# A rank-two matrix update as one product with the rows p and w on two partitions each, in a graph network kernel on eight cores

### What is the reference?

```python
def _L1_gnn_ref(features, A, W1, b1, W2, b2):
    deg = jnp.sum(A, axis=0) + jnp.sum(A, axis=1) - jnp.diagonal(A)
    d_inv_sqrt = jnp.where(deg > 0, jax.lax.rsqrt(deg), 0.0)
    L = jnp.diag(deg) - A
    L_norm = d_inv_sqrt[:, None] * L * d_inv_sqrt[None, :]
    _, U = jnp.linalg.eigh(L_norm)
    agg = jnp.einsum('mn,bnd->bmd', U.T, features)
    h = jax.nn.relu(agg @ W1 + b1)
    out = h @ W2 + b2
    return jnp.einsum('nm,bmd->bnd', U, out)
...
x = _layernorm(x + _L0_gnn_ref(x, adj, ...), axis=-1)
x = _layernorm(x + _L1_gnn_ref(x, adj, ...), axis=-1)
x = _layernorm(x + _L2_gnn_ref(x, ..., adj, ...), axis=-1)
x = _layernorm(x + _L3_gnn_ref(x, adj, ...), axis=-1)
```

### What was edited?

The product of p and w takes one matmul in place of two. A tile h_pairs holds, for each of two alternating steps, two 128-partition operands that are zero but for two rows: side 0 has p on partition 0 and w on partition 32, side 1 has w on partition 0 and p on partition 32. One product of side 0 and side 1 then is p by w plus w by p. GpSimd writes p for side 0 as before, ScalarE writes p for side 1 in a new operation behind its copy of the row, and VectorE writes w twice, the copy for side 0 first. TensorE waits for all of them. The tile is cleared once at the start, and two pairs of semaphores for square roots are merged into one pair.

```diff
-        reflectors, h_rows_sb = sb("reflectors", [P, 4, 2, P + TRACKED]), sb("h_rows_sb", [P, 10, P + TRACKED])
+        reflectors, h_rows_sb = sb("reflectors", [P, 4, 2, P + TRACKED]), sb("h_rows_sb", [P, 6, P + TRACKED])
+        h_pairs = sb("h_pairs", [P, 4, P + TRACKED])
...
-        def h_operand(n, h):
-            return h_rows_sb[:, 2 * n + h % 2, :]
...
-        def p_row(h):
+        def h_pair(h, side):
+            return h_pairs[:, 2 * side + h % 2, :]
+
+        def p_row(h, side):
+            return h_pair(h, side)[32 * side:32 * side + 1, :]
+
+        def w_row(h, side):
+            return h_pair(h, side)[32 - 32 * side:33 - 32 * side, :]
+
+        def a_row(h):
             return h_row(1, h)
...
                 k, n = h + 1, tracked_until(h + 1)
-                p, w = h_operand(1, h), h_operand(2, h)
                 pe.wait_ge(s["h_p"], h + 1)
+                pe.wait_ge(s["h_p_turned"], h + 1)
                 pe.wait_ge(s["h_w"], h + 1)
-                mm(h_mat[:, k:n], p[:, 0:P], w[:, k:n], start=False, stop=True, skip_group_check=True)
-                mm(h_mat[:, k:P], w[:, 0:P], p[:, k:P], start=False, stop=True, skip_group_check=True).then_inc(s["h_rank"], 1)
+                mm(h_mat[:, k:n], h_pair(h, 0)[:, 0:P], h_pair(h, 1)[:, k:n], start=False, stop=True,
+                   skip_group_check=True).then_inc(s["h_rank"], 1)
...
                 act.wait_ge(s["h_rows"], h + 1)
                 f(a_row(h)[:, k:n], h_a[:, k:n], ACT.Copy).then_inc(s["h_a_row"], 1)
+                act.wait_ge(s["h_pv"], h + 1)
+                f(p_row(h, 1)[:, k:P], pv(h)[:, k:P], ACT.Copy, scale=before(h, SIGMA)).then_inc(s["h_p_turned"], 1)
...
-                    pool.tensor_tensor(p_row(h)[:, k:P], pv(h)[:, k:P], before(h, SIGMA).broadcast_to([1, P - k]), ALU.mult)\
+                    pool.tensor_tensor(p_row(h, 0)[:, k:P], pv(h)[:, k:P], before(h, SIGMA).broadcast_to([1, P - k]), ALU.mult)\
                         .then_inc(s["h_p"], 1)
...
-                stt(w_row(h)[:, k:wide], raw(h)[:, k:wide], scalar(h, MIXED), z_row(h)[:, k:wide], ALU.mult, ALU.subtract).then_inc(s["h_w"], 1)
+                stt(w_row(h, 0)[:, k:P], raw(h)[:, k:P], scalar(h, MIXED), z_row(h)[:, k:P], ALU.mult, ALU.subtract)
+                stt(w_row(h, 1)[:, k:wide], raw(h)[:, k:wide], scalar(h, MIXED), z_row(h)[:, k:wide], ALU.mult, ALU.subtract)\
+                    .then_inc(s["h_w"], 1)
...
+            dve.memset(h_pairs[:, :, :], 0.0)
```

More of the change, by code:

```diff
@@ L299, in pv, with z_row @@
             return h_row(0, h)
-        def p_row(h):
+        def h_pair(h, side):
[5 more added lines that the diff above has]
+        def a_row(h):
             return h_row(1, h)
-        def w_row(h):
+        def z_row(h):
             return h_row(2, h)
[L307 to L311, removed]
         scratch, act_scratch = tmp[0:1, 0:P], tmp[0:1, P:2 * P]
@@ L393, in graph_layers @@
             l0_relu l0_out l0_out_sb l0_out_read l0_norm l0_turned x_ready x_second ln_var ln_std ln_scale
-            deg_in deg_std bn_var bn_std x_first j_w j_w_sb j_vw j_off j_d j_osq j_dif j_dsq j_sign j_sum j_hyp
+            root_in root_out x_first j_w j_w_sb j_vw j_off j_d j_osq j_dif j_dsq j_sign j_sum j_hyp
             j_den j_inverse j_t j_root j_b j_bt j_x j_y j_v1 j_y_sb j_v1_sb j_y2 j_y2_sb j_p1 j_f j_f_sb j_v
             j_vt j_v_sb j_vt_sb j_vv j_m h_copied h_ct h_col h_a_row h_rows h_c h_sum h_lead h_norm h_rv h_scale
-            h_p h_pv h_pv_kept h_w h_rank h_kept0 h_kept1 h_kept2 h_kept3 pool_chain basis_pe basis_turned_sb
+            h_p h_p_turned h_pv h_pv_kept h_w h_rank h_kept0 h_kept1 h_kept2 h_kept3 pool_chain basis_pe basis_turned_sb
             basis_z_sb basis_n_sb h_z image_pe e_signs signs_dve l1_agg l1_agg_sb l1_hid l1_hid_kept
@@ L1234, in degrees @@
             def degrees():
-                act.wait_ge(s["deg_in"], 1)
-                f(sc[:, 2:4], sc[:, 2:4], ACT.Sqrt).then_inc(s["deg_std"], 1)
+                act.wait_ge(s["root_in"], 1)
+                f(sc[:, 2:4], sc[:, 2:4], ACT.Sqrt).then_inc(s["root_out"], 1)
             def edge_columns(k, to):
@@ L1298, in l0_root @@
             def l0_root(k, n):
-                act.wait_ge(s["bn_var"], 1 if k == 0 else 2)
-                f(sc[:, 27 + k:27 + k + n], sc[:, 27 + k:27 + k + n], ACT.Sqrt).then_inc(s["bn_std"], 1)
+                act.wait_ge(s["root_in"], 2 if k == 0 else 3)
+                f(sc[:, 27 + k:27 + k + n], sc[:, 27 + k:27 + k + n], ACT.Sqrt).then_inc(s["root_out"], 1)
             def l0_relu(n):
@@ L1960, in graph_matrices @@
                 link(ts(POS, DEG, 0.0, None, ALU.is_gt))
-                ts(DINV, DEG, 1e-30, None, ALU.max).then_inc(s["deg_in"], 1)
+                ts(DINV, DEG, 1e-30, None, ALU.max).then_inc(s["root_in"], 1)
                 dve.wait_ge(s["edge_cols"], 2)
@@ L1966, in graph_matrices @@
                 stt(rank[:, 0, :], s_col[:, 0:EC], -float(E), con[:, C_KEY:C_KEY + EC], ALU.mult, ALU.add).then_inc(s["edge_cols"], 1)
-                dve.wait_ge(s["deg_std"], 1)
+                dve.wait_ge(s["root_out"], 1)
                 link(dve.reciprocal(sc[:, 2:4], sc[:, 2:4]))
@@ L2045, in l0_moments @@
                     link(tt(mean_var[:, 0:1], mean_var[:, 0:1], v_cols[:, VR_B2:VR_B2 + 1], ALU.add))
-                ts(sc[:, 27 + k:27 + k + n], mean_var[:, 1::2], EPS, None, ALU.add).then_inc(s["bn_var"], 1)
+                ts(sc[:, 27 + k:27 + k + n], mean_var[:, 1::2], EPS, None, ALU.add).then_inc(s["root_in"], 1)
             def l0_factors(k, n, col, g, be):
                 mean, std, scale = sc[:, 12:12 + 2 * n:2], sc[:, 27 + k:27 + k + n], bn[:, col:col + 2 * n:2]
-                dve.wait_ge(s["bn_std"], 1 if k == 0 else 2)
+                dve.wait_ge(s["root_out"], 2 if k == 0 else 3)
                 link(dve.reciprocal(std, std))
```

### Where does the old version spend its time?

The page is one execution under the profiler, slowest core; times in us unless marked ns, Lnnn a source line. Parts: engine busy times, 40 slices in busy tenths (PEclk is TensorE's granted clock), DMA queues, the critical chain, the costliest instruction groups (busy, mean ns, idle before and its releaser), DMA issues.

```text
span 424.4 us, 8389 instructions; the slowest of 8 cores (420.0 to 424.4 us)
## 1 busy us (share of the span) xinstructions
PE 352.8 (83%) x2088; PEld 275.0 (65%) x2088; DVE 320.4 (75%) x1412; ACT 279.2 (66%) x980; POOL 164.5 (39%) x602
## 2 busy tenths in 40 slices
PE   0597798888988977958788988898799989989993
PEld 0386676666767766737465765666677849758892
DVE  3768899989999997995778788789766666444655
ACT  0845677778777776755887787876456441576774
POOL 0045655666665666552545455455400000001200
PEclk9999999999999999987999999999999999999999
DMA  7993000000000000000000000000000000000001
GB/s 125 277 253 95 2 2 2 2 2 2 2 0 3 2 2 2 2 0 2 1 0 4 0 3 0 1 2 2 1 2 0 2 0 2 1 2 0 0 2 49
DMA packets 6911, 9.02 MB, mean 21 GB/s; under 512 B 672, under 2 KB 3664, under 8 KB 6864
## 3 DMA queue, kind: packets, MB, share of 16 engines
q1 hardware_dynamic: 6626, 8.35, 7.0%
q10 hardware_dynamic: 238, 0.16, 1.0%
HBM read 7.93 MB, written 0.52 MB: 20 GB/s over the span
## 4 chain that ended last, share of the span: by engine, by line
PE 40%; DVE 28%; ACT 12%; issue 11%; POOL 6%; DMA 2%; DVEq 0%; ACTq 0%; POOLq 0%
PE bank L1152 6%; PE bank L1160 3%; DVE h_rows_sb L2185 2%; DVE h_rows_sb L2212 2%; PE bank L697 2%; DVE reflectors L2207 2%; DMA e_int<-in_L_gnn_src 2%; DVE tmp L2181 2%; PE bank L676 2%; PE bank L549 2%; PE bank L945 1%; DVE hv L2202 1%; DVE reflectors L2178 1%; ACT h_rows_sb L1449 1%; PE bank L698 1%
## 5 line engine op out<-in xcount | busy, mean ns | idle before, releaser
L676 PE MATMUL bank<-a_sb,pair 128*128 128x161 f32 (+62 forms) x126 | 29.3, 315 | 13.7 <-ACT a_sb L1441 13.3
L1904 POOL COPY hid_t<-feat_t 128x128 f32<-128x128 f32 (+1 forms) x10 | 4.3, 463 | 91.1 <-DVE feat_t L2543 91.1
L666 PEld LDWEIGHTS bank<-hv,reflectors 128*128 128x128 f32 x124 | 21.5, 196 | 26.3 <-DVE reflectors L2178 17.6
L697 PE MATMUL bank<-h_rows_sb 128*128 128x161 f32 (+62 forms) x126 | 29.5, 317 | 5.8 <-DVE h_rows_sb L2185 5.7
L676 PEld LDWEIGHTS bank<-a_sb,pair 128*128 128x128 f32 x126 | 20.6, 200 | 20.8 <-ACT pair L1428 17.4
L549 PE MATMUL bank<-at,w_t 128*128 128x512 f32 x64 | 32.8, 595 | 0.0
L1702 ACT ACTIVATE hid_t<-bank,gate_b 128x128 f32<-128x128 f32 (+3 forms) x72 | 26.2, 424 | 6.9 <-PE bank L1160 4.0
L1768 POOL TENSOR_TENSOR hv<-reflectors,hv 1x1 f32<-1x1 f32 x63 | 11.4, 180 | 43.5 <-DVE hv L2208 43.5
L1757 POOL TENSOR_SCALAR hv<-hv,reflectors 1x1 f32<-1x1 f32 x63 | 16.1, 256 | 29.2 <-DVE reflectors L2178 25.7
L1449 ACT ACTIVATE h_rows_sb<-bank 1x161 f32<-1x161 f32 (+62 forms) x63 | 16.2, 257 | 15.6 <-PE bank L676 13.6
L2174 DVE SCALAR_TENSOR_TENSOR h_rows_sb<-h_rows_sb,hv,bank 1x161 f32<-1x161 f32 (+62 forms) x63 | 20.1, 318 | 6.5 <-ACT h_rows_sb L1449 4.9
(11 more groups left out here) (412 smaller groups left out, 1162.7 us busy)
## 6 DMA issues: line engine op xcount, KB each, us to landing
out<-x SPq DMA_DIRECT2D x2, 256.0 KB, 2.3
con<-in_constants SPq DMA_DIRECT2D x1, 483.5 KB, 3.7
w_nat<-in_L_gnn_W SPq DMA_DIRECT2D x2, 128.0 KB, 8.8
e_int<-in_L_gnn_src ACTq DMA_DIRECT2D x1, 128.0 KB
l_w<-in_L_gnn_W SPq DMA_DIRECT2D x2, 64.0 KB
wg<-in_L_gnn_Wg SPq DMA_DIRECT2D x2, 64.0 KB
adj_n<-in_adj SPq DMA_DIRECT2D x1, 64.0 KB, 4.9
x<-in_x SPq DMA_DIRECT2D x4, 0.5 KB, 11.9
```

Source lines behind the costliest of these rows:

```text
L666: mm(h_ct, raw_operand(h), factor_operand(h), start=True, stop=True).then_inc(s["h_ct"], 1)
L676: mm(bank[5][:, k:n], pair[:, h:h + 2 * P - 1:2], a_sb[:, k:n], start=True, stop=True).then_inc(s["h_rows"], 1)
L697: mm(h_mat[:, k:n], p[:, 0:P], w[:, k:n], start=False, stop=True, skip_group_check=True)
```

### How fast was the old version?

| | |
|---|---|
| median of 3 runs | 427.77 us (426.48 to 428.19) |
| the profiled execution, its own time | 426.22 us |
| its span, slowest core (cores 420.0 to 424.4) | 424.4 us |
| granted TensorE clock, mean of the cores | 0.976 to 0.985 |
| TensorE busy | 352.8 us, 83% |
| VectorE busy | 320.4 us, 75% |
| ScalarE busy | 279.2 us, 66% |
| GpSimd busy | 164.5 us, 39% |
| chain that ended last | TensorE 40%, VectorE 28%, ScalarE 12%, issue 11%, GpSimd 6%, DMA 2% |

### What happened to the run time?

Change in run time: +4.1%.

The changed kernel takes 445.61 us (median of 6 runs), against 427.12 us for the kernel before beside it: a ratio of 1.0411, 95% interval 1.037 to 1.0452. It is 18.5 us slower by the medians, and 17.6 us by the ratio. Two of the six runs of the changed kernel (454.55 and 462.21 us) and one of the kernel before (436.17 us) had a die at a lower clock and are left out of the ratio; the other four of the changed kernel took 444.14 to 445.83 us.

A forecast was written before the change was run, and what follows sets the result against it. The prediction took VectorE's serial work in every step to bound the kernel more often than TensorE's update products. It summed 427.8 + 7.3 (VectorE's added write) - 2 (less wait for TensorE) = 433.1 us, range 426 to 441 us.

The forecast's parts named there:

- VectorE has more of the chain than the update's products: In the update's stretch, VectorE's serial work stands on the chain of waits more often: w row 2%, second product 1%.
- The second write costs 26 steps times 0.28 us, 7.3 us, and idle time takes it in the others: VectorE's added w write costs 0.28 us in the 26 steps with w on the chain; short idle time absorbs the rest.
- ScalarE's copy costs nothing: ScalarE's added copy of p, 0.26 us a step, runs beside VectorE's work at the step's front; charged nothing.
- The removed product gives back 2 us: In the update, less waiting for TensorE returns up to the second product's 4 us on the chain; 2 us taken.
- From w to the updated matrix the change is neutral: On this path the product starts 0.28 us later but ends one product earlier, so about no net cost.
- The sum: Whole kernel: 427.8 us before, plus 7.3 for VectorE's write, minus 2 for less TensorE waiting, gives 433.1 us.

### Why the prediction had the direction right and the size wrong

The measured outcome is 445.61 us against 427.12 us, 18.5 us slower; the forecast was 433.1 us, some 5.3 us slower, with a range that ended at 441 us. The main cause is VectorE's second write of w, which cost 15.1 us alone and 8.1 us as the last part added. The next is ScalarE's copy of p, 10 us alone and 3.9 us as the last part. Taking the product away paid for at most 3 us of it.

**VectorE has more of the chain than the update's products: right.** The second write alone, beside the two old products, took 442.69 us against 427.63 us, 15.1 us. Put into the changed kernel last, on top of ScalarE's copy, the same write is worth 8.1 us (437.55 to 445.61 us; without it the update lacks w by p). Which of the two it is depends on what is already slow, but by either it is the largest part.

**The second write costs 26 steps times 0.28 us, 7.3 us, and idle time takes it in the others: this step failed.** The measured 15.1 us is 54 times 0.28 us, of 63. The main error is the number of steps. It was worked out from the share of the one line L2185 on the chain (2% of the span, 8.5 us, over a duration of 0.33 us). Followed step by step on core 3, the chain runs through w in 31 steps. But an operation put into VectorE's order delays everything behind it there, and the chain runs through some VectorE operation between one w and the next in 46 steps: in 31 of them w itself, in 3 more the norm, the sizes or pv, and in most of the others the front of the next step. With only the second write added, these 46 steps were 58. The size was a little off too. A w to partition 0 occupies 0.28 us, as was said, but the added one, to partition 32, occupied 0.33 us in the median (0.32 us in the step shown), since the next operation did not start before its end. An estimate from these is 46 times 0.28 to 0.33 us, 13 to 15 us. No run wrote the second w to partition 0, so whether the partition is the reason stays open.

Idle time did not take it. VectorE was idle for 41.4 us of the 278.8 us between the first and last w before, and for 43.1 us of 298.1 us after, with 17.7 us more work. It was made of waits for other engines' results in the loop, and these waits moved on with the loop.

The Trainium skill ("TensorE: Matmul & The Clock Gate", section "Architectural detail: the array is 16× 32×32, not 1× 128×128") says that VectorE and ScalarE run their queues as strict first-in, first-out. The trace agrees: the sweep's operation that started 0.27 us after w before (155.95 to 156.22 us) stands behind both writes after, and starts 0.60 us after the first (164.07 to 164.67 us).

**ScalarE's copy costs nothing: this step failed.** The reasons given were that ScalarE is 72% busy and that the copy runs beside VectorE's work. Alone, beside the two old products, the copy made the kernel 10 us slower (437.68 us), and in the changed kernel without the second w 10.5 us (437.55 us). On top of the second w it adds only 3.9 us (441.74 to 445.61 us) with one product, or 5.5 us (442.69 to 448.2 us) with two. Two things were mis-sized. The copy takes 0.374 us, not the 0.257 us of the row's copy that stood in for it. And it was put right behind the row, in front of work that TensorE and GpSimd wait for: in a turn of the sweeps ScalarE's copy `square` of the sweep's matrix started 1.27 us after the row's copy in place of 0.79 us. When only the copy of p was added, TensorE's wait for `square` over the 16 turns grew from 7.5 to 15.3 us, and GpSimd's wait for ScalarE's squares in `diag_mat` from 12.4 to 20.4 us. VectorE's idle time in the stretch grew from 41.4 to 53.2 us. How much of the 10 us came by each wait was not separated.

The Trainium skill ("ScalarE: Activation LUTs", section "What ACT_TABLE_LOAD costs") gives an ACTIVATE with immediate scale and bias 186 ns and 0.833 ns an element, and 93 ns more for each operand that is a pointer. An estimate by it for 96 elements with a pointer as scale is 359 ns; the trace shows 0.38 us for that copy, so it roughly agrees.

**The removed product gives back 2 us: right in size, by a partly wrong account.** With only the second product left out (and half of the update with it) the kernel took 425.89 us against 427.63 us, a ratio of 0.9974 with an interval from 0.9939 to 1.001. Leaving it out under both writes was worth about 2.6 us (448.2 to 445.61 us), with intervals that overlap. The 2 us was half of a share of the chain that the page rounds to 1%, so that it fits is partly luck. The product's 24.5 us in the list of groups was never there to gain: at an equal clock of 0.98 TensorE's busy time fell by 12.2 us, its idle time grew from 43.1 to 53.0 us, and the stretch fell from 278.3 to 276.0 us. On four of the eight cores the clock over the stretch fell to 0.95 or 0.96, and there nothing was gained.

**From w to the updated matrix the change is neutral: not tested by itself.** The added write makes the product start some 0.3 us later, and the product left out was worth 12.2 us of TensorE's busy time over 63 steps, 0.19 us a step and not 0.39, so by these sizes the path is about 0.1 us longer. It was an argument about one path, while VectorE's 15.1 us and ScalarE's 10 us came by their orders.

**The sum.** The forecast was +7.3 for VectorE, 0 for ScalarE and -2 for TensorE. The measured parts are +15.1 for VectorE's write alone, 10 for ScalarE's copy alone, 20.6 for both together, and -2.6 for leaving out the product beside both (448.2 to 445.61 us), which gives 18.

**The clock.** The mean granted TensorE clock fell, from 0.976 to 0.985 on the cores before to 0.945 to 0.962 after, while TensorE waited more. In the kernel with only the second w added, the two cores at 0.985 had spans of 434.1 and 434.4 us, and the other six at 0.962 to 0.975 spans of 437.1 to 441.4 us. The four cores at 0.985 in the kernel before had 421.1 to 424.4 us, 422.1 us on average. So at an equal clock the second w costs about 12 us, and some 3 of its 15.1 us go with the lower clock. With only ScalarE's copy added, the four cores at 0.977 and 0.978 had stretches of 287.2 to 288.4 us, against 279.0 us on the core at 0.976 before: about 9 us at a like clock. So the two added writes cost most of their time without any loss of clock. No core of the changed kernel reached 0.98. From its cores in the four runs of 444.14 to 445.83 us, whose spans rise by 2.3 us for each 0.01 that the clock is lower, an estimate is that some 6 of its 18 us go with the lower clock. This is read from cores side by side; no run held the clock fixed.

The clock's two levels are 2.4 and 1.2 GHz in the Trainium skill ("TensorE: Matmul & The Clock Gate", section "What's actually happening"), which ties the lower one to an idle engine. The trace agrees in direction: 0.98 over the update's stretch before and 0.93 after, where TensorE was idle for 64.5 us in place of 44.1 us. The sum of idle time alone does not set it: with only the second w added, a core whose TensorE was idle for 55.7 us of its stretch kept 0.98.

### What carries over to other kernels?

The share of one line on the chain is too low a price for an operation added beside it. In a loop of waits between engines that run in order, count every step in which any later operation of that engine is on the chain (here 46 of 63, where the line itself had 31), and expect more steps to join as the engine gets slower (here 58). Trading a matmul for writes of one row is a poor trade where the matmul overlaps others and the writes delay what stands behind them: here 2 to 3 us against 20. Charge an operation on a 72% busy engine by what stands directly behind it in that engine's order, not by the engine's busy share.

### What did the runs show of the hardware that was not expected?

ScalarE's copy of one row of 65 to 127 elements with its scale read from memory took 0.374 us in the median, while VectorE's two-operand write of a row of the same length took 0.31 us in the median and 0.34 us on average. That write, to partition 32 between operations on partition 0, kept the next one back until its end; the write to partition 0 let it start 0.07 us earlier. Leaving out a product of two records of 277 ns each (0.39 us of listed busy time a step) took away 12.2 us of TensorE's busy time in 63 steps at an unchanged clock, 0.19 us a step. The granted clock is not set by the kernel alone. With only the second w added, it lay between 0.962 and 0.985 on the eight cores of one execution, and the spans differed by up to 7 us with it. Nor does it belong to a core: core 6 had 0.985, 0.970, 0.962 and 0.985 in four executions.
